# A four-layer gated cross-attention model on one core: layer 1's product with the values one slot later, and a new order of the first loads' work

**Trace summary.** How to read it: one execution, slowest core, us unless ns; L and a number is a source line. 1 busy time by engine, 2 the same in 40 slices (tenths; PEclk the granted TensorE clock), 3 DMA queues, 4 the chain that set the end, 5 groups by cost and what they waited for, 6 DMA issues and landing times.

```text
span 3049.6 us, 44660 instructions
## 1 busy us (share of the span) xinstructions
PE 2785.1 (91%) x16824; PEld 2351.4 (77%) x16824; DVE 1933.6 (63%) x4541; ACT 1310.7 (43%) x2160; POOL 182.9 (6%) x234
## 2 busy tenths in 40 slices
PE   5989999878887999999998788979999999999999
PEld 4888899755675888788886566658887878889998
DVE  5455444578776688878454676775988884543443
ACT  2456455444232434343443443233343434455554
POOL 1000000110022000000101110130000000000000
PEclk9899999899897999999999898989999999999999
DMA  2010111000010111101110000002010110011111
GB/s 89 21 35 29 35 49 63 27 1 1 25 34 20 70 35 42 35 28 49 35 41 1 15 1 19 29 18 77 28 35 28 42 49 22 16 62 49 42 49 42
DMA packets 33807, 105.87 MB, mean 35 GB/s; under 512 B 4220, under 2 KB 8931, under 8 KB 33213
## 3 DMA queue, kind: packets, MB, share of 16 engines
q1 hardware_dynamic: 33597, 103.02, 10.3%
HBM read 100.91 MB, written 2.10 MB: 34 GB/s over the span
## 4 chain that ended last, share of the span: by engine, by line
PE 70%; DVE 22%; issue 4%; ACT 3%; POOL 1%; SPq 0%; DMA 0%; DVEq 0%; ACTq 0%; POOLq 0%
PE wide L1101 12%; PE wide L1102 12%; PE wide L1103 11%; PE wide L1516 10%; PE bank L1116 5%; PE bank L1101 4%; PE bank L1103 3%; PE bank L1102 3%; DVE tiny L2183 2%; PE wide L1413 2%; DVE P L2427 2%; DVE MASK L2428 2%; DVE P L2436 1%; DVE MASK L2434 1%; PE bank L1601 1%
## 5 line engine op out<-in xcount | busy, mean ns | idle before, releaser
L1836 ACT ACTIVATE H_raw<-wide,cols 128x512 f32<-128x512 f32 x544 | 373.6, 688 | 860.0 <-PE wide L1103 859.2
L1516 PE MATMUL wide<-W_raw,H_raw 128*128 128x256 f32 x2176 | 520.9, 383 | 22.1 <-DVE X L2298 22.1
L1101 PE MATMUL wide<-XT_hi,W_hi 128*128 128x512 f32 x1088 | 476.9, 438 | 4.4 <-ACT H_raw L1836 2.2
L1516 PEld LDWEIGHTS wide<-W_raw,H_raw 128*128 128x128 f32 x2176 | 411.8, 191 | 87.4 <-issue 25.5
L1102 PE MATMUL wide<-XT_lo,W_hi 128*128 128x512 f32 x1088 | 430.8, 396 | 0.0
L1103 PE MATMUL wide<-XT_hi,W_lo 128*128 128x512 f32 x1088 | 428.8, 394 | 0.0
L2291 DVE TENSOR_TENSOR H_lo<-H_raw,H_hi 128x512 fp32r<-128x512 f32 x272 | 188.3, 692 | 242.6 <-ACT H_hi L1839 240.9
L1101 PE MATMUL wide<-W_hi,H_hi 128*128 128x256 f32 x1088 | 312.2, 287 | 2.9 <-DVE X L2298 2.9
L1102 PE MATMUL wide<-W_lo,H_hi 128*128 128x256 f32 x1088 | 311.8, 287 | 0.0
L1103 PE MATMUL wide<-W_hi,H_lo 128*128 128x256 f32 x1088 | 311.7, 287 | 0.0
L1103 PEld LDWEIGHTS wide<-XT_hi,W_lo 128*128 128x128 f32 x1088 | 206.6, 190 | 47.7
(11 more groups left out here) (290 smaller groups left out, 4997.2 us busy)
## 6 DMA issues: line engine op xcount, KB each, us to landing
W_raw<-in_blocks SPq DMA_DIRECT2D x136, 512.0 KB, 3.5
V_raw<-in_blocks SPq DMA_DIRECT2D x37, 512.0 KB, 3.7
X<-in_x SPq DMA_DIRECT2D x4, 512.0 KB, 7.4
V_whole<-in_up_embed SPq DMA_DIRECT2D x2, 1024.0 KB, 4.9
out<-X SPq DMA_DIRECT2D x4, 512.0 KB, 4.2
P<-in_ctxw SPq DMA_DIRECT2D x5, 256.0 KB, 5.8
rows<-in_rows SPq DMA_DIRECT2D x1, 1024.0 KB, 5.4
P<-in_ctxw SPq DMA_DIRECT2D x5, 128.0 KB, 6.1
```

Of the source, the lines that this page charges most:

```text
L1101: e.matmul(out, lh, rh, start=first, stop=False, skip_group_check=True)
L1516: m = e.matmul(out, raw[:, i * P:(i + 1) * P], j.wd[f // 4].hold.it[2][:, f % 4 * D:(f % 4 + 1) * D], start=f == 0 and i % 2 == 0, stop=f ...
L1836: e.activation(raw[:, :], j.ups[p].it[:, :], ACT.Gelu, bias=bias).then_inc(j.gelu[p][0], 1)
```

**Timings so far.**

| what | us |
|---|---|
| time, median of 3 runs | 3048.77 (3048.32 to 3051.22) |
| profiled execution: its time, its span | 3051.41, 3049.6 |
| TensorE busy in the span | 2785.1 (91%) |
| VectorE busy, ScalarE busy | 1933.6 (63%), 1310.7 (43%) |
| layer 1's attention, 636 to 762: TensorE, VectorE, ScalarE busy of 126 | 105.46, 103.79, 64.34 |
| the same of the second sequence, 1740 to 1872, of 132 | 110.50, 102.77, 63.18 |
| granted clock in these two stretches | 0.96, 0.91 |
| TensorE idle ahead of the values' product, waiting for VectorE's copy, all of the run | 46.1, in 34 waits |
| VectorE busy in the first 20 us | 3.12, in 14 instructions |
| the split of the output's low part on VectorE | 0.42 each |

**Reference program.**

```python
# layer 1: the latents (tokens of x) ask the context and themselves; 4 heads of 64
xn, ln = layernorm(ctx), layernorm(latents)
q  = ln @ Wq.T
kv = concatenate([xn @ Wkv.T, ln @ Wlkv.T], axis=1)      # 77 + 1024 keys
qn, kn = rmsnorm(q, qn_g) * SCALE, rmsnorm(k, kn_g)
attn = where(mask, qn @ kn.T, -max); attn = softmax(attn)
x = x + tanh(g_xattn[1]) * ((attn @ v) @ Wo.T + bo)
# start: layernorm of the context, two layernorms of x, layer 0's queries (weights a0),
# rows of biases times tanh(g), and the router's gate weights
```

**Patch.** The product with the values moves to the head of the following slot (rank 0.05). Both phases of `out1` go into one slot, three after the tile's first. The turned probabilities are kept in one of the four big weight buffers instead of two buffers of the ring P. The normalised keys of a sequence's second chunk use a buffer of the ring H instead of QS. At the start, phase 1 of `load` goes from slot 1 to slot 9 and the split of weights a0 from slot 2 to slot 4. Assertions on the order of jobs are added; they emit nothing.

```diff
-    small(Job("load", 2), 0)
+    small(Job("load", 2), 0, [0, 9])
     small(Job("context", 4), 1)
-    weights("a0", 0, 2)
+    weights("a0", 0, 4)
...
                 put(at0 + h + 1, 0.1, job, 2)
                 put(at0 + h + 1, 0.3, job, 3)
-                put(at0 + h + 1, 0.5, job, 4)
-            end = small(Job("out1", 2, tile=t, b=b), at0 + 2)
+                put(at0 + h + 2, 0.05, job, 4)
+            job, end = Job("out1", 2, tile=t, b=b), at0 + 4
+            put(at0 + 3, 0.15, job, 0)
+            put(at0 + 3, 0.7, job, 1)
...
-                j.kn, j.tn = qs_ring.take(), tn_ring.take()
-                j.kn_words = j.kn.it
+                j.kn, j.tn = (h_ring if j.tile // CT % CPB else qs_ring).take(), tn_ring.take()
+                j.kn_words = j.kn.it[3] if j.tile // CT % CPB else j.kn.it
...
-                j.ps4, j.p_turned, j.pT, j.pT_at = [], [], [pT_ring.take(), p_ring.take(), p_ring.take()], []
+                j.ps4, j.p_turned, j.pT, j.pT_at = [], [], [pT_ring.take(), big_ring.take()], []
+                j.pT_words = [j.pT[1].it[3][:, r * 1024:(r + 1) * 1024] for r in range(2)]
...
-                for i in range(3):
+                for i in range(2):
                     j.pT[i].until(j.pv)
```

More of the change, by code:

```diff
@@ L295, in product_keys @@
         return e
[L297 to L300, removed]
     s = middle(0, f1)
@@ L304, in timeline @@
     s = product_keys(0, s, 13)
-    _, s = last_attention(0, s, 2)
+    for i, c in enumerate(chunks_of(0)):
+        e = tokens(6, c, s + i)
+    attend(3, 0, e, 2)
     s = middle(1, max(s, f2) + 4)
@@ L308, in timeline @@
     s = product_keys(1, s, 12)
-    ready, _ = last_attention(1, s, 2)
+    for i, c in enumerate(chunks_of(1)):
+        e = tokens(6, c, s + i)
+    ready, _ = attend(3, 1, e, 2)
     f4 = experts(3, 1, max(f3, ready), 0, EXPERTS)
@@ L635, in plan_tokens @@
                 xt_at[j.c] = (j.hi[1], j.lo[1])
+                at["key", j.c] = j.key
         def plan_out(j, n_e, w, p, first):
@@ L887, in plan_router @@
         def plan_router(j, p):
+            assert p > 1 or at["key", j.c] == j.key, "not the tokens of this layer"
             if p == 0:
@@ L1020, in plan_peer @@
         def plan_peer(j, p):
+            assert p > 1 or at["key", j.tile // CT] == j.key, "not the tokens of this layer"
             c = j.tile // CT
@@ L1446, in tensor @@
                             for r in range(2):
-                                src = j.pT[0].it[0:KC, r * P:(r + 1) * P] if blk == TPB else j.pT[1 + r].it[:, blk * P:(blk + 1) * P]
+                                src = j.pT[0].it[0:KC, r * P:(r + 1) * P] if blk == TPB else j.pT_words[r][:, blk * P:(blk + 1) * P]
                                 m = e.matmul(j.q.ops.it[64 * r:64 * r + 64, c * P:(c + 1) * P],
@@ L1804, in scalar @@
                         wait_free(j.pT[1])
-                        e.activation(j.pT[1].it[:, 0:512], j.ps4[1].it[:, :], ACT.Copy).then_inc(j.pT_at[1][0], 1)
+                        e.activation(j.pT_words[0][:, 0:512], j.ps4[1].it[:, :], ACT.Copy).then_inc(j.pT_at[1][0], 1)
                     elif p == 3:
                         e.wait_ge(*j.p_turned[3])
-                        e.activation(j.pT[1].it[:, 512:1024], j.ps4[3].it[:, :], ACT.Copy).then_inc(j.pT_at[3][0], 1)
+                        e.activation(j.pT_words[0][:, 512:1024], j.ps4[3].it[:, :], ACT.Copy).then_inc(j.pT_at[3][0], 1)
                 elif kind == "out1":
@@ L2200, in vector @@
                         if p == 2:
-                            wait_free(j.pT[2])
-                        e.tensor_copy(j.pT[2].it[:, (p - 2) * 512:(p - 1) * 512], j.ps4[i].it[:, :]).then_inc(j.pT_at[i][0], 1)
+                            wait_free(j.pT[1])
+                        e.tensor_copy(j.pT_words[1][:, (p - 2) * 512:(p - 1) * 512], j.ps4[i].it[:, :]).then_inc(j.pT_at[i][0], 1)
                 elif kind == "out1":
```

**Outcome.** Change in run time: -0.28%.

The changed kernel takes 3042.15 us (median of 11 runs, 3033.2 to 3047.69) against 3049.28 us for the kernel before, run beside it (11 runs, 3043.35 to 3052.23). The ratio is 0.9972 (95% interval 0.9962 to 0.9983), about 8.5 us less of 3049.

The account below looks back on a forecast made before the run. VectorE's chain from scores to scaling (about 5.9 us) was taken to bound layer 1's slots, and VectorE's queue the start. Sum: 3049 - 9 (layer 1) - 3 (start) = 3037 us, range 3027 to 3047.

Parts of the forecast that it names:

- The start: Start of the kernel: statistics start near 16 in place of 21.57, first queries about 5 us earlier, net 3 us gained.
- the moved constants: At the start: their work, at most 3.12 us of VectorE, comes back inside the first attention and may cost 2 us.
- slots without a projection: Layer 1: turn starts 6.04 us after the scores, VectorE's chain takes 5.9, so about 0.1 of 1.38 us comes back.
- Slots with a projection: Layer 1: turn starts 6.49 us after the scores, VectorE's chain takes 5.9, so about 0.6 of 1.38 us comes back.
- Slots at the lower clock: Layer 1: their products are longer, so more of the 1.38 us stop comes back there; no separate size given.
- What is saved stays saved: Behind the start and layer 1: nothing is released by anything else, TensorE is busy 91%, so the whole gain stays.
- The output's low part: Layer 1, VectorE's queue: its earlier split costs some; in the slower case 0.42 us in each of 16 tiles.
- The way to the other side: Layer 1's VectorE chain grows, constants delay first softmaxes 3 us, tokens still wait: about 8 us lost, 3057 us; slower 0.06.

**Why the prediction was right in its direction, and wrong in its parts.**

The change makes the kernel about 8.5 us faster (ratio 0.9972, interval 0.9962 to 0.9983); 12 us were forecast, 3 from the start and 9 from layer 1. **Two causes share the gain. At the start, the split of the first weights, which waited 4.45 us on VectorE for ScalarE's half while the tokens' statistics stood behind it, no longer stands there: with the new start alone the kernel gains about 5.2 us (ratio 0.9983, 0.9972 to 0.9994), and moving only that split gives the same 0.9983. In layer 1, the stop of the values' product is filled, though only in the slots where TensorE has enough other work: with the new layer 1 alone the kernel gains about 4.3 us (0.9986, 0.9972 to 0.9999).** The intervals overlap too far to say which is the larger. That the total came near the forecast is in part luck: the start gave more than was foreseen and layer 1 about half, and not where it was foreseen.

In layer 1 a slot is the stretch from one pair of heads' scores to the next; every second slot also projects a tile's output. The turn is TensorE's transposition of the scaled probabilities.

- *The start: the queries come 5 us earlier, less 2 for the moved constants.* Right in its mechanism, mis-sized in both terms. The statistics start at 13.51 in place of 21.57 and the second chunk's tokens are turned 9.3 us earlier. The moved constants cost more than 2 us, and not inside the softmaxes: TensorE waits 4.62 us, ahead of the first query's turn, until VectorE has split the gate weights. 5.7 us are left. The prediction overlooked that TensorE's own wait for these weights moves with the job. It also overlooked GpSimd, which adds the moved rows to the tokens: 1.6 of the 9.3 us come from VectorE's normalisation no longer running beside that addition (1.38 us in place of 3.00). Loads land at other times in each run: over the traces the first query's turn starts at 44.8 to 47.2 us in three kernels with the old start and at 40.6 to 41.8 in four with the new one, 4.5 us apart on average. The Trainium skill, "PSUM — Partial Sum Buffer", section "Engine vs sequencer instructions", says that the queues of ScalarE, VectorE and GpSimd are strictly first in, first out; the trace agrees, with statistics held behind a split that waited 4.45 us.
- *Layer 1, slots without a projection: the stop of 1.38 us turns into a wait for the scaled probabilities, and 0.1 us comes back.* Right: the wait is 1.30 us and the slot 9.25 us after 9.28. Where the chain runs was only half seen. With VectorE's copy moved to ScalarE the slot stayed at 9.2 us, as VectorE then waits 0.27 us for ScalarE's exponentials; the copy had lain in that hole for the most part.
- *Slots with a projection: 0.6 us each come back.* Wrong, nothing does (9.9 and 9.88 us). The 0.6 us was the difference between 6.49 us from the end of the scores to the turn and VectorE's chain of 5.9 us, taken as room. It was not: behind that chain VectorE adds the projected output to the tokens (0.48 us), and the turn takes the PSUM bank that this frees. In the kernel before the addition starts at 660.34 and the turn at 660.97. With the query's product moved behind the values' product the turn waits 0.83 us for the addition and starts 6.49 us after the scores again; that slot takes 9.8 us, so 0.1 us comes back and not 0.6. The change put a second wait in front: once the values' product no longer stands between the turns and the next query's product, that product needs a bank which VectorE's copy has not freed, and TensorE waits 1.70 us.
- *Slots at the lower clock give more back.* In part, and others did too. In the pair of profiles the pairs of the two sequences took 3.1 and 6.4 us less from the first scores to the last. The last four slots of each sequence, where TensorE also has work of the feed-forward part, gave 4.5 and 3.0 us (the first sequence lost 1.4 elsewhere), some of them at a granted clock of 1.00 (11.31 to 9.61 us): there TensorE's own work is longer than VectorE's chain, and the stop is filled. The prediction named no such slots. The lower clock was taken as given, and it moved: four slots with the 1.70 us wait took 11.5 us in place of 9.9. With the query's product put behind the values' product those slots took 9.8 us at a granted clock of 1.00, and the kernel 3034.3 us (ratio 0.9945, 0.9931 to 0.9959), 8 us below the change. So most of what the bank's wait costs, it costs through the clock. The Trainium skill, "TensorE: Matmul & The Clock Gate", section "HAM oscillation — how this bites in real kernels", describes a loop in which longer waits, for DMA, let the clock fall, so that the next burst of products starts at half rate. Here a wait of 1.70 us was enough in four slots, with 3.09 us for a product of 1.92 us behind it, and in others of the same wait the clock stayed at 1.00.
- *What is saved stays saved.* Not all of it in layer 1. The last product comes a slot later, so the feed-forward part starts 20.4 us after the last scores in place of 18.4, in each sequence: about 4 us of the pairs' gain go back. The stretch behind it took 72.7 us in both sequences in place of 68.3 and 71.5, but that is not the change's doing: with the old order and one copy on ScalarE it took 72.9 us twice. It goes with the granted clock, under either order: 68.3 to 69.5 us at 0.93, 71.5 to 72.9 at 0.88. One profile shows which slots changed, not the net gain: time and clock vary from run to run (3033.2 us at a mean granted clock of 0.960, 3047.69 at 0.954, of the same kernel).
- *The output's low part, earlier in VectorE's queue, costs some.* It does not show: VectorE has 0.61 us to spare ahead of the maximum in that slot.
- *The way to the other side: 8 us lost.* Its terms, 16 x 0.42 and 3 us, add up to 9.7 us and not 8. Neither came true.

Left open: which pattern of work and waits lowers the clock. It is not the length of the longest wait alone. With the copy on ScalarE in the new order, waits of 1.56 and 1.54 us left the clock at 1.00; in the old order, waits of 1.56 and 1.48 us stood beside 0.88 to 0.96 in almost every slot, and that kernel gained nothing that can be told from none (0.9993, 0.9984 to 1.0002).

**What to carry to other kernels.**

Before a stop is filled by moving work, follow the loop once round: if the engine that is waited for sets the period, the stop only moves, here from 1.38 us ahead of one product to 1.30 us ahead of the next turn; it is filled only where the waiting engine has more work of its own than the other (11.31 to 9.61 us). Take a gap between two engines for room only when nothing in the other engine's queue explains it: the 0.6 us here were one more instruction. Ask for each moved job what it shares besides data, above all the buffers of a ring taken in order, the waits that an engine executes for others' sake, and what a third engine does with its result: the new stops here (1.70 us for a bank, 4.62 us for a split that the first queries do not need) were of that kind. And at the start of a program, nothing that waits for a late load belongs ahead of work whose data have landed.

**What the runs showed of the hardware.**

TensorE's clock made a wait worth more, or less, than its length. The wait of 1.70 us cost 0.1 us in slots at full clock (9.9 against 9.8 us with the wait broken up) and 1.6 us more where the granted clock fell behind it. The same work in another order, with waits of nearly the same length, ran at 1.00 (slots of 9.2 and 9.8 us) or at 0.88 to 0.96 (most 10.2 to 10.4 us).

VectorE was slower while GpSimd worked beside it: four normalisations of 128x256 from SBUF took 3.00 us during GpSimd's addition of the rows and 1.38 us without it, and the split of the gate weights 0.72 against 0.20 us. In all eight traces the 3.00 us stand where the two overlap, and the 1.38 where they do not.
